# TensorE's order of scores and pairs of maxima within a key tile of attention

### Which function is being tuned?

```python
attn = jnp.einsum('bhqd,bhkd->bhqk', q, k) * scale
attn_w = jax.nn.softmax(attn, axis=-1)
out = jnp.einsum('bhqk,bhkd->bhqd', attn_w, v)
...
x = x + jnp.tanh(g_xattn[0]) * _L0_xattn_ref(_layernorm(x, axis=-1), ctx_1024, ctx_1024, ...)
```

### What was edited?

The two pairs of a key tile follow its second and its fourth score, where they followed its first and its third. Everything else stays as it was, VectorE's and ScalarE's programs included.

```diff
                             for h in range(HPU):
                                 scores(b, g, kt, h)
-                                if ahead and h in (0, 2):
+                                if ahead and h in (1, 3):
                                     ahead_scores(b, g, kt, h // 2)
                             if kt:
                                 weigh(b, g, kt - 1)
```

### What did one profiled run look like?

How to read it: one execution, slowest core, us unless ns; L and a number is a source line. 1 busy time by engine, 2 the same in 40 slices (tenths; PEclk the granted TensorE clock), 3 DMA queues, 4 the chain that set the end, 5 groups by cost and what they waited for, 6 DMA issues and landing times. The chain is left out here.

```text
span 614.0 us, 18320 instructions
## 1 busy us (share of the span) xinstructions
PE 554.1 (90%) x6473; PEld 259.5 (42%) x6478; DVE 531.4 (87%) x679; ACT 445.5 (73%) x886; POOL 263.9 (43%) x372
## 2 busy tenths in 40 slices
PE   6999997899899989999999999999999973988485
PEld 3555654244344424444444444444445321333264
DVE  3899989899999969899899899899899746689888
ACT  2667766247777867897897897897897771788694
POOL 7699996701233434214214314324323210899300
PEclk9999999569999989999999999999999997899889
DMA  8759877523432333242342243253240000000035
GB/s 291 238 164 294 242 203 203 154 55 68 81 65 64 77 61 63 55 89 63 57 89 62 59 86 63 60 85 61 62 90 8 2 2 1 0 2 0 0 104 172
DMA packets 61255, 55.20 MB, mean 90 GB/s; under 512 B 11040, under 2 KB 58784, under 8 KB 61216
## 3 DMA queue, kind: packets, MB, share of 16 engines
q1 hardware_dynamic: 61216, 54.70, 36.1%
HBM read 37.62 MB, written 16.78 MB: 89 GB/s over the span
## 5 line engine op out<-in xcount | busy, mean ns | idle before, releaser
L857 ACT ACTIVATE prob<-st_ps 128x512 f32<-128x512 f32 x512 | 281.2, 596 | 71.9 <-PE st_ps L716 64.9
L916 DVE TENSOR_REDUCE negm<-mx_ps 128x2 f32<-128x1024 f32 x256 | 300.1, 1206 | 17.6 <-PE mx_ps L724 17.4
L716 PE MATMUL st_ps<-q,k 98*32 98x512 bf16 x2048 | 182.5, 385 | 4.4 <-ACT prob L857 4.0
L724 PE MATMUL mx_ps<-k,q 96*32 96x512 bf16 x2048 | 164.8, 396 | 7.5 <-DVE negm L916 3.8
L748 PE MATMUL pv_ps<-prob,v_u 128*32 128x512 f32 x1024 | 133.7, 594 | 1.4 <-ACT prob L857 1.4
L716 PEld LDWEIGHTS st_ps<-q,k 98*32 98x32 bf16 x2048 | 58.6, 96 | 94.6 <-ACT prob L857 40.5
L724 PEld LDWEIGHTS mx_ps<-k,q 96*32 96x32 bf16 x2048 | 55.3, 98 | 79.3 <-DVE negm L916 25.5
L1084 POOL TENSOR_TENSOR msplit<-negm,onesf 128x16 bf16<-128x16 f32 x32 | 7.1, 221 | 135.6 <-DVE negm L916 125.7
L1104 POOL TENSOR_TENSOR normal<-turned,recip 128x256 f32<-128x256 f32 x32 | 19.9, 621 | 79.9 <-DVE recip L930 79.9
L748 PEld LDWEIGHTS pv_ps<-prob,v_u 128*32 128x32 f32 x1024 | 32.1, 111 | 27.3 <-ACT prob L857 3.0
L298 POOL TENSOR_TENSOR parts<-work 128x512 bf16<-128x512 f32 x32 | 38.4, 1206 | 7.1 <-DVE work L286 6.1
(11 more groups left out here) (126 smaller groups left out, 709.5 us busy)
## 6 DMA issues: line engine op xcount, KB each, us to landing
qk_parts<-parts SPq DMA_DIRECT2D x96, 128.0 KB, 2.8
k<-qk_parts SPq DMA_DIRECT2D x192, 64.0 KB, 2.8
q<-qk_parts SPq DMA_DIRECT2D x192, 64.0 KB, 2.9
ctx<-in_ctxT SPq DMA_DIRECT2D x8, 512.0 KB, 4.5
X<-in_x SPq DMA_DIRECT2D x8, 512.0 KB, 7.7
out<-X SPq DMA_DIRECT2D x7, 512.0 KB, 2.9
q<-mrow SPq DMA_DIRECT2D x64, 4.0 KB, 2.5
wf<-in_w_down SPq DMA_DIRECT2D x1, 704.0 KB, 5.0
```

Source lines behind the costliest of these rows:

```text
L716: last = nc.tensor.matmul(score_bank(i)[lo:lo + COLS, :], k6[g][:, h, kt * P + lo:kt * P + lo + COLS], q6[g][:, h, :], start=True, stop=True)
L724: last = nc.tensor.matmul(pair[lo:lo + COLS, qt % 2, :], q6[g][0:ROWS, h, qt * P + lo:qt * P + lo + COLS], k6[g][0:ROWS, h, :], start=True ...
L857: nc.scalar.activation(prob[kt % 2][:, h, :], score_bank(HPU * kt + h)[:], ACT.Exp, scale=SCALE).then_inc(exp_done, 1)
L916: nc.vector.tensor_reduce(negm[g % 2][:, lo:lo + 2], pair[:], op=ALU.max, axis=AX.X, negate=True).then_inc(mx_read, 1)
```

### How fast was the old version?

| What | us |
|---|---|
| Median of three runs | 617.26 |
| The profiled execution, and its span | 615.77, 614.0 |
| PE, VectorE (DVE), ScalarE (ACT), GpSimd busy | 554.1, 531.4, 445.5, 263.9 |
| From 290 to 440 us: PE, VectorE, ScalarE busy | 150.00, 137.75, 124.97 |
| In it, granted clock of PE | 1.00 |
| 512 exponentials (L857), mean of one | 281.2, 0.596 |
| 256 reductions to maxima (L916), mean of one | 300.1, 1.206 |

### Did it help?

Change in run time: +0.55%.

The changed kernel takes 619.13 us (median of 10 runs, 617.82 to 620.97), the kernel before 616.12 us (10 runs, 614.09 to 617.42): ratio 1.0055, with a 95% interval of 1.0038 to 1.0072. It is 3.0 us slower. The profiled execution has a span of 617.1 us, against 614.0.

A forecast was written before the change was run, and what follows sets the result against it. PE binds in attention. Eight key tiles at 0.4 us give 3.3, the rest 0.3 to 0.5, some 3.6 us a batch; about six batches give 21 us, a little over half taken: 12 us, so 629 us, range 618 to 641.

The forecast's parts named there:

- Slower, by about 12 us: Whole kernel: 12 us slower, 629 us, range 618 to 641; chance of slower by over 0.5% 0.78.
- TensorE binds, and the fourth score loses its 0.4 us of slack: Attention key tiles: PE busy 150.0 of 150 us; fourth score comes 1.09 us after the first but needs 1.12.
- The loop: Key tile: from fourth score, second pair, value product and next tile's first score; about 2.63 us, level with PE's work.
- The rest: Loss per batch outside the eight key tiles with a sum or square of x1: 0.3 to 0.5 us.
- the special tiles: Eight of a batch's 16 key tiles, where ScalarE also does a sum or square of x1: 3.3 us a batch.
- Eight tiles with a sum or square of x1 lose 0.4 us each, 3.3 us a batch: Attention key tiles: ScalarE needs 2.5 us before the next first exponential against 2.03 allowed, losing nearly 0.5 us, partly caught up.
- the extra: ScalarE's sum or square of x1 in eight of a batch's 16 key tiles: 0.50 + 0.19 us.
- Overlap with stalls that were there, so a little over half: Attention: part of 21 us overlaps existing stalls on VectorE's maxima and the exponentials, so 12 us is taken.
- The strongest way to the other side, ScalarE better fed while a pair waits: Second pair's wait for VectorE: one more score ahead feeds ScalarE, PE's stalls shrink, 613 us; chance of over 0.5% faster 0.08.

### Why was the prediction wrong in size and right in direction?

**The outcome and its cause.** The kernel became 3.0 us slower because TensorE has next to no idle time in attention (a plain key tile takes 2.60 us, all of it matmuls), and both moved pairs took away slack that hid short waits: 0.40 us in each batch of the middle, 2.85 us in the whole of attention. With only the second pair moved a batch loses 0.18 us, because the fourth score then asks for the first exponential just as it ends. The remaining 0.22 us comes when the first pair moves too. It reaches VectorE one score (0.22 us) later at the head of stretches in which VectorE does not pause, and putting one single first pair back gave 0.14 us a batch at the first output projection. The two halves do not add up: the first pair moved alone costs 0.74 us a batch (622.1 us in all), in part because the two pairs then stand close together and TensorE waits for VectorE. From 240 to 425 us its loader then stands before pairs for VectorE's maxima for 5.8 us (3.9 before the change); with the second pair moved too it does not wait for them at all. Those waits are too short to be the whole of the 0.74 us, which was not divided further. Most of the last 0.08 us of the first pair's share lies in the second tiles of three units (2.69 us against 2.67 with only the second pair moved); its cause was not tested.

**Slower, by about 12 us (forecast 629 us).** The direction was right, the size four times too large. The medians of both kernels mix granted clocks; at about the same mean clock (0.964 before, 0.963 after) the spans are 612.2 to 612.6 us and 616.0 to 616.8, so the change costs 3.4 to 4.6 us there, still far from 12.

**TensorE binds, and the fourth score loses its 0.4 us of slack.** Right. The loop was put at 2.63 us and the plain tiles went from 2.60 to 2.61 or 2.62. The rest, put at 0.3 to 0.5 us a batch outside the special tiles, is of the size of the whole loss of 0.40, though it was made up in another way than I said. The fourth score is what limits the first tile of the second unit (2.69 us, 2.59 before).

**Eight tiles with a sum or square of x1 lose 0.4 us each, 3.3 us a batch.** This is the step that failed, and it carried nearly the whole sum. I gave ScalarE 0.6 us for each of three exponentials and 0.69 for the extra, 2.5 us in a loop that allows 2.03. (Eight times 0.4 is also 3.2 and not 3.3, which changes nothing.) But the length of one instruction is not the spacing of two. A group of four exponentials in the changed kernel lasts 2.06 us, one alone 0.60: they start (2.06 - 0.60) / 3 = 0.49 us apart. The extra adds as much, as ScalarE's timeline of the changed kernel shows:

```profile
315.13 0.51 ACT L874 ACTIVATE unused<-X,negmean 128x256 bf16 x1
...
315.53 0.20 ACT L874 ACTIVATION_READ_ACCUMULATOR unused<-X,negmean  x1
315.62 2.24 ACT L857 ACTIVATE prob<-st_ps 128x512 f32<-128x512 f32 x4
...
318.09 1.03 PE L748 MATMUL pv_ps<-prob,v_u 128*32 128x512 f32 x8
```

From the square's start to the next exponential it is 0.49 us. Three exponentials and the extra are 4 x 0.49 = 1.96 us, just inside 2.03. Tiles with an extra but nothing else lose 0.01 to 0.02 us, as plain ones do. An extra is felt in three tiles a batch, by 0.08 or 0.09 us and not 0.4: in the first tile of a unit the second score waits for the fourth exponential of the tile before, which the extra has put off, and the first pair no longer goes between the first score and the second. In the third unit that tile takes 2.62 us in the first batch, without extras, and 2.72 in the second, with them (before the change 2.60 and 2.64). With only the second pair moved it takes 2.71 us in the middle batches by the wait of the fourth score instead: the two waits take each other's place and do not add. The page of before said it already: 512 exponentials of 0.596 us are 305 us end to end, and they covered 281.2. The Trainium skill, "ScalarE: Activation LUTs", section "What ACT_TABLE_LOAD costs", says that back-to-back ACTIVATEs overlap by about 93 ns. The trace agrees closely: 0.60 - 0.49 is 0.11 us.

**The first pair's later start.** It was not in the sum at all, and it is what moves the loss from 0.18 us a batch to 0.40. I had counted both pairs' spacing for VectorE and found it unchanged, which is so, but not that both come a score later relative to the value product and the projection that wait for VectorE's later work.

**Overlap with stalls that were there, so a little over half.** Something of it is real: the third tile of the fourth unit went from 2.76 to 2.61 us, and the second of the first unit from 2.73 to 2.69. It is about 0.2 us a batch.

**The strongest way to the other side, ScalarE better fed while a pair waits.** The second pair moved alone is that case at its best. By the medians it came out even (616.8 us against 617.0, interval 0.9989 to 1.0026), not at 613 us, and that it came out even is in part luck of the clock. At a mean granted clock of 0.963 or 0.964 it took 613.8 to 614.5 us (spans) against 612.2 to 612.6 before, and its trace loses 0.18 us a batch.

### What carries over to other kernels?

Where engines overlap their own instructions, cost a chain by the spacing of back-to-back instructions, which a merged group gives (its length less one, by its count less one), and not by the mean length of one; group busy time below count times mean is the sign. When a producer is reordered, ask of each consumer two things: whether a buffer's release now comes just in time, and whether a consumer that works without pause starts its stretch later. Compare traces by a marker that every tile has, and totals only at the same granted clock, since a total can hide a random part as large as the effect.

### What did the runs show of the hardware that was not expected?

After nearly equal stalls of TensorE, of 2.7 to 3.4 us, the granted clock behaved differently from execution to execution. It was 0.50 and 0.61 in the 7 us after it in the changed kernel, 0.57 in 4 us and then 1.00 in the kernel before, and 1.00 all through with the first pair of one tile put back, after the same 3.36 us idle as in the changed kernel. The four tiles took 17.13, 15.24 and 14.37 us. The Trainium skill, "TensorE: Matmul & The Clock Gate", section "What's actually happening", says that the window in which activity is watched runs freely and so makes the number of slow matmuls vary between runs of one kernel. These executions agree with that in kind. One kernel also varies in its mean clock: 24 executions of the kernel before had 0.948 to 0.964, with spans of 616.2 to 617.3 us at 0.948 and 612.2 to 612.6 at 0.964. Where in the kernel its clock differed is not shown, as it was profiled once.

The first exponential of a unit can start about 0.07 us later after its score than others (330.19 - 329.68 = 0.51 us, against 327.50 - 327.06 = 0.44). In the first tile of the second unit it is 0.51 or 0.52 us in the third to seventh batch, in the old order as in the new. After the change it is 0.44 in the first, second and eighth, and there the tile takes 2.61 us instead of 2.69. In ScalarE's program the third to seventh batch are one loop and the other three are written out. So these 0.08 us are lost only in the loop; what in the loop delays the exponential was not tested.
